# Attention and mixture-of-experts block: routing weights repeated by DMA, silu of the gate in PSUM

### What does this kernel compute?

```python
logits = x @ Wr + br
aff = sigmoid(logits)
top_v, top_i = top_k(aff, 8)
top_w = top_v / (sum(top_v) + 1e-09)
w_full = zeros((T, 32)); w_full[arange(T)[:, None], top_i] = top_w
shared = (silu(x @ Wg_s + bg_s) * (x @ Wu_s + bu_s)) @ Wd_s + bd_s
gate = silu(einsum('th,ehi->eti', x, Wg) + bg[:, None, :])
up = einsum('th,ehi->eti', x, Wu) + bu[:, None, :]
down = einsum('eti,eih->eth', gate * up, Wd) + bd[:, None, :]
routed = einsum('te,eth->th', w_full, down)
x = x + gb * (shared + routed)
```

### What was edited?

The routing weights of a tile are transposed one tile ahead, copied from PSUM to `flat` (32 rows of 512), stored to a tensor in HBM, and read back by eight DMAs with each row repeated over 64 partitions, into four groups `wide` of four pairs each. The matmul with `pick` and all that prepares `pick` are gone. Silu of the gate is written to the two PSUM banks that held the weights; VectorE first multiplies it by `wide`, then (up + bias) by that product. Routing runs for one tile at a time, with the sigmoid once a tile, and several helper steps stand at other units.

```diff
             def spread(t, r):      # on SyncE; new
+                flatten(t, r)
+                for g in range(GROUPS):
+                    wait_apart(sp, attn_in, ATTN_IN, (hidden, (t - 1) * UNITS + GROUP * (g + 1)))
+                    widen(t, g)
+                store(t - 1)
...
+            def flatten(t, r):
+                wait_apart(sp, attn_in, ATTN_IN, (weight_flat, t + 1))
+                sp.dma_start(flat_out[row(t)].rearrange("a g j e t -> (a g j e) t"), flat[:, r, :])\
+                    .then_inc(flat_stored, 16)
+                wait_apart(sp, attn_in, ATTN_IN, (flat_stored, 16 * (t + 1)))
+            def widen(t, g):
+                for e in range(2):
+                    sp.dma_start(wide[g][e * INNER:(e + 1) * INNER, :, :],
+                                 flat_out[row(t), g, :, e, :].broadcast_to([INNER, GROUP, HALF]))\
+                        .then_inc(widened[g], 16)
...
+            flatten(0, 0)
+            sp.wait_ge(score_mm, BLOCKS * BATCH * HEADS)
+            widen(0, 0)
+            widen(0, 1)
+            sp.wait_ge(y_mm, 2 * BATCH)
+            widen(0, 2)
+            widen(0, 3)
...
             def hidden_of(t, p, r):
                 dve.wait_ge(silu_done, g + 1)
+                if p < PAIRS:
+                    if p % GROUP == 0:
+                        wait_apart(dve, ffn_in, FFN_IN, (widened[p // GROUP], 32 * (t + 1)))
+                    dve.tensor_tensor(prod[:, r, :], gs_ps[r], wide[p // GROUP][:, p % GROUP, :], ALU.mult)\
+                        .then_inc(prod_done, 1)
+                    dve.wait_ge(prod_done, t * PAIRS + p + 1)
                 dve.wait_ge(up_mm, g + 1)
...
-                dve.scalar_tensor_tensor(prod[:, r, :], up_ps[r], b2[:, 1, p:p + 1], gs[:, r, :], ALU.add, ALU.mult)\
-                    .then_inc(prod_done, 1)
                 dve.wait_ge(act_split, CREDIT + g - 1)
-                dve.wait_ge(prod_done, t * PAIRS + p + 1)
-                dve.tensor_tensor(hf[:, r, :], prod[:, r, :], weight_ps[r], ALU.mult).then_inc(hidden, 1)
+                dve.scalar_tensor_tensor(hf[:, r, :], up_ps[r], b2[:, 1, p:p + 1], prod[:, r, :], ALU.add, ALU.mult)\
+                    .then_inc(hidden, 1)
...
             def high_weight(t, r, bank=misc_ps):
                 act.wait_ge(weight_turned, t + 1)
-                act.activation(weightT[0:3 * EXPERTS, r, :], bank[0:3 * EXPERTS, :], ACT.Copy).then_inc(weight_high, 1)
+                act.activation(flat[:, r, :], bank[0:EXPERTS, :], ACT.Copy).then_inc(weight_flat, 1)
+                act.activation(weightT[:, r, :], bank[:], ACT.Copy).then_inc(weight_high, 1)
...
             def silu(t, p, r):
-                if p >= 2 or not is_first(t):
+                if p == PAIRS:
                     act.wait_ge(hidden, g - 1)
+                elif p >= 2:
+                    act.wait_ge(prod_done, t * PAIRS + p - 1)
+                elif p == 0 and not is_first(t):
+                    act.wait_ge(prod_done, t * PAIRS)
+                to = prod[:, r, :] if p == PAIRS else gs_ps[r]
                 act.wait_ge(gate_mm, g + 1)
-                act.activation(gs[:, r, :], gate_ps[r][:], ACT.Silu, bias=b2[:, 0, p:p + 1]).then_inc(silu_done, 1)
+                act.activation(to, gate_ps[r][:], ACT.Silu, bias=b2[:, 0, p:p + 1]).then_inc(silu_done, 1)
...
             def up_gate(t, g, p, q, r):
                 if p >= 2 or not is_first(t):
                     pe.wait_ge(hidden, g - 1)
-                if p < PAIRS:
-                    pe.matmul(weight_ps[r], pick[:, p, :], weightT[:, q, :], start=True, stop=True)
                 split3(pe, up_ps[r], hl(w3_hl, 1, p), right).then_inc(up_mm, 1)
...
             def tile_body(b, u, ahead, more=True):      # on TensorE
-                    if ahead and p == 8:
+                    if more and p == 5:
+                        if not is_first(t):
+                            pe.wait_ge(out_done, t)
+                        turn_weights(t + 1, q1)
+                    if ahead and p == 9:
                         turn_x2(t + 2)
-                    if ahead and p == 9:
+                    if ahead and p == 11:
                         logits(t + 2, q)
-                    if more and p == 14:
-                        turn_weights(b + u, q1)
```

More of the change, by code:

```diff
@@ L24 @@
 UNITS = PAIRS + 1
+GROUPS = 4
+GROUP = PAIRS // GROUPS
 LN_EPS = 1e-5
@@ L130, in sem, with f32 @@
             return ctx.enter_context(nc.semaphore(name))
+        def f32(ap):
+            return ap.bitcast(F32)
         x = sb("x", [P, BATCH * BLOCKS, P])
@@ L179, in bass_adaln_attention_moe @@
         top_inv = sb("top_inv", [P, BLOCKS])
-        weight3 = sb("weight3", [P, BLOCKS, 3 * EXPERTS])
         ln_mod = sb("ln_mod", [P, 2])
@@ L190, in bass_adaln_attention_moe @@
         mask = probs[:, 6 * P:7 * P]
-        gs = probs[:, 0:2 * HALF].rearrange("p (r t) -> p r t", r=2)
         prod = probs[:, 2 * HALF:4 * HALF].rearrange("p (r t) -> p r t", r=2)
@@ L199, in bass_adaln_attention_moe @@
         weightT = v_hl[:, 0, :].rearrange("p (r t) -> p r t", r=2)
-        pick_raw = [wq[0:2 * EXPERTS, :, :], wo[0:2 * EXPERTS, :, :]]
-        pick = qT_hl[:, :, :].rearrange("p a (u n) -> p (a u) n", n=P)
+        weight4 = wq
+        flat = probs[0:EXPERTS, 6 * HALF:8 * HALF].rearrange("p (r t) -> p r t", r=2)
+        wide = [f32(part).rearrange("p (j t) -> p j t", j=GROUP) for part in (
+            qT_hl[:, :, :].rearrange("p a t -> p (a t)"), kT_hl[:, :, :].rearrange("p a t -> p (a t)"),
+            wo_hl[:, :, :, :].rearrange("p a h e -> p (a h e)"),
+            arena[:, 6 * UNITS * P:6 * UNITS * P + GROUP * HALF])]
+        flat_out = nc.dram_tensor("flat_out", [BATCH * TILES, GROUPS, GROUP, 2, HALF], F32, kind="Internal").ap()
         turned = [psum("turned0", [P, HALF]), psum("turned1", [P, HALF])]
@@ L214, in bass_adaln_attention_moe @@
         up_ps = [scores[0][:, 0:HALF], scores[0][:, HALF:]]
-        weight_ps = [scores[1][:, 0:HALF], scores[1][:, HALF:]]
+        gs_ps = [scores[1][:, 0:HALF], scores[1][:, HALF:]]
         c_loaded = sem("c_loaded")
@@ L224, in bass_adaln_attention_moe @@
         ffn_in = sem("ffn_in")
-        pick_loaded = sem("pick_loaded")
+        flat_stored = sem("flat_stored")
+        widened = [sem(f"widened{g}") for g in range(GROUPS)]
         stored = sem("stored")
@@ L277, in bass_adaln_attention_moe @@
         bd_split = sem("bd_split")
-        pick_done = sem("pick_done")
         spare_zero = sem("spare_zero")
@@ L293, in bass_adaln_attention_moe @@
         weight_high = sem("weight_high")
+        weight_flat = sem("weight_flat")
         weight_split = sem("weight_split")
@@ L310, in bass_adaln_attention_moe @@
         CREDIT = 2
-        def f32(ap):
-            return ap.bitcast(F32)
         def row(b):
@@ L348, in is_first @@
             return isinstance(t, int) and t == 0
+        ATTN_IN = 16 * 7
         block = ctx.enter_context(nc.Block())
@@ L381, in _, with store, spread @@
                 sp.dma_start(bd3[k * EXPERTS:(k + 1) * EXPERTS, :], bd).then_inc(ffn_in, 16)
[L383 to L386, removed]
             od = out.rearrange("b (n p) e -> p (b n) e", p=P)
-            with sp.Fori(0, BATCH * TILES) as t:
-                sp.wait_ge(out_done, t + 1)
-                sp.dma_start(od[:, bass.ds(t * 4, 4), :], x[:, bass.ds(t * 4, 4), :]).then_inc(stored, 16)
+            def flatten(t, r):
[8 more added lines that the diff above has]
+                        .then_inc(widened[g], 16)
+            def store(t):
+                wait_apart(sp, attn_in, ATTN_IN, (out_done, t + 1))
+                sp.dma_start(od[:, bass.ds(t * 4, 4), :], x[:, bass.ds(t * 4, 4), :]).then_inc(stored, 16)
+            def spread(t, r):
+                flatten(t, r)
[10 more added lines that the diff above has]
+            widen(0, 3)
+            spread(1, 1)
+            with sp.Fori(0, BATCH - 1) as b:
+                spread(b * TILES + 2, 0)
+                spread(b * TILES + 3, 1)
+            store(BATCH * TILES - 1)
             sp.wait_ge(stored, 16 * BATCH * TILES)
-        ATTN_IN = 16 * 7
         FFN_IN = 16 * 16
@@ L523, in _ @@
             heads(BATCH - 1)
-            pool.wait_ge(score_mm, BLOCKS * BATCH * HEADS)
-            pool.memset(f32(pick), 0.0).then_inc(pick_done, 1)
             pool.wait_ge(ffn_in, FFN_IN)
@@ L529, in _ @@
             split_x2(0, 0)
[L530 to L534, removed]
             tile_body(0, 0, True)
@@ L781, in add_br, with tile_blocks, top_eight, choose @@
                 last.then_inc(logit_done, 1)
-            def top_eight(b):
-                wait_apart(dve, ffn_in, FFN_IN, (aff_done, b + 1))
-                for k in range(BLOCKS):
+            def tile_blocks(u):
+                return slice(4 * u, 4 * u + 4)
+            def top_eight(t, u):
+                wait_apart(dve, ffn_in, FFN_IN, (aff_done, t + 1))
+                for k in range(4 * u, 4 * u + 4):
```

(80 more changed lines are left out.)

### Where does the old version spend its time?

One profiled execution on the slowest core, in us unless ns is written; L12 is line 12 of the kernel. 1 busy time (PEld: TensorE's weight loads), 2 busy tenths in 40 slices (PEclk: granted clock), 3 DMA queues, 4 the chain that ended last, 5 costly groups with the idle time before them and its releaser, 6 DMA issues.

```text
span 1072.7 us, 20967 instructions
## 1 busy us (share of the span) xinstructions
PE 1023.2 (95%) x5556; PEld 859.4 (80%) x5556; DVE 816.8 (76%) x2056; ACT 648.3 (60%) x1328; POOL 543.8 (51%) x607
## 2 busy tenths in 40 slices
PE   5999999999999999999999999988999999999997
PEld 4788888888888788888888888767877877777886
DVE  5788887688878688788777888878687677777664
ACT  2666665466666466667556676656565565556554
POOL 4554544545454444554345544426655555555554
PEclk9999999999999999999999999999999999999999
DMA  8000000000000000000000000000000000000000
GB/s 286 2 0 0 0 0 1 1 0 0 0 0 0 0 0 0 0 0 0 0 1 2 0 0 0 20 1 1 1 11 11 1 10 10 0 10 1 11 11 10
DMA packets 12742, 10.75 MB, mean 10 GB/s; under 512 B 2048, under 2 KB 11808, under 8 KB 12320
## 3 DMA queue, kind: packets, MB, share of 16 engines
q1 hardware_dynamic: 12704, 10.30, 3.1%
HBM read 8.20 MB, written 2.10 MB: 10 GB/s over the span
## 4 chain that ended last, share of the span: by engine, by line
PE 76%; DVE 12%; issue 5%; ACT 2%; POOL 2%; DMA 1%; DVEq 0%; SPq 0%; POOLq 0%; ACTq 0%
PE mixed L330 21%; PE turned L1179 11%; PE scores L330 9%; PE turned L330 8%; PE scores L1167 7%; PE scores L1169 6%; PE scores L1168 6%; PE project L330 5%; DVE probs L577 2%; DVE probs L866 2%; PE scores L1326 2%; DVE pT_hl L596 2%; DVE probs L870 1%; POOL pT_hl L504 1%; DVE yT L771 1%
## 5 line engine op out<-in xcount | busy, mean ns | idle before, releaser
L330 PE MATMUL mixed<-pT_hl,v_hl 128*128 128x512 f32 (+3 forms) x1152 | 283.1, 363 | 10.9 <-DVE pT_hl L596 10.9
L962 ACT ACTIVATE pT_hl<-turned 128x512 fp32r<-128x512 f32 (+3 forms) x384 | 183.9, 489 | 118.2 <-PE turned L1179 107.2
L504 POOL TENSOR_TENSOR pT_hl<-probs,pT_hl 128x512 fp32r<-128x512 f32 x136 | 176.0, 1295 | 146.2 <-ACT pT_hl L1058 145.9
L433 POOL TENSOR_SCALAR probs<-probs,rtotal 128x512 f32<-128x512 f32 (+6 forms) x224 | 165.4, 743 | 156.1 <-DVE rtotal L583 154.2
L596 DVE TENSOR_TENSOR pT_hl<-turned,pT_hl 128x512 fp32r<-128x512 f32 (+3 forms) x384 | 206.8, 552 | 18.5 <-ACT pT_hl L962 15.2
L330 PEld LDWEIGHTS mixed<-pT_hl,v_hl 128*128 128x128 f32 x1152 | 185.3, 189 | 41.4 <-DVE pT_hl L596 21.1
L954 ACT ACTIVATE probs<-probs,nmax 128x512 f32<-128x512 f32 (+6 forms) x224 | 160.3, 717 | 34.9 <-DVE nmax L577 34.9
L577 DVE CUSTOM_DVE_ANT_0 probs<-scores,fence 128x512 f32<-128x512 f32 (+6 forms) x224 | 152.3, 684 | 37.7 <-PE scores L1169 36.1
L1179 PE MATMUL turned<-eye,probs 128*128 128x128 f32 x1152 | 175.3, 274 | 1.5 <-issue 1.0
L1179 PEld LDWEIGHTS turned<-eye,probs 128*128 128x128 f32 x1152 | 138.5, 140 | 29.5 <-DVE pT_hl L596 3.5
L866 DVE SCALAR_TENSOR_TENSOR probs<-scores,b,probs 128x512 f32<-128x512 f32 x128 | 95.8, 749 | 81.1 <-PE scores L330 69.4
(11 more groups left out here) (141 smaller groups left out, 1445.0 us busy)
## 6 DMA issues: line engine op xcount, KB each, us to landing
x<-in_L_attn_x_dram SPq DMA_DIRECT2D x4, 512.0 KB, 7.5
out_dram<-x SPq DMA_DIRECT2D x8, 256.0 KB, 2.3
w<-in_L_ffn_Wg_dram SPq DMA_DIRECT2D x1, 1024.0 KB, 7.0
w<-in_L_ffn_Wu_dram SPq DMA_DIRECT2D x1, 1024.0 KB, 7.3
w<-in_L_ffn_Wd_dram SPq DMA_DIRECT2D x1, 1024.0 KB, 9.1
wq<-in_L_attn_Wq_dram SPq DMA_DIRECT2D x1, 512.0 KB, 5.2
peT<-in_pe_dram SPq DMA_DIRECT2D x1, 512.0 KB, 5.4
qT<-in_L_attn_Wo_dram SPq DMA_DIRECT2D x1, 512.0 KB, 6.5
```

The lines of the kernel that those rows point to most:

```text
L330: mm = pe.matmul(to, left[a], right[c], start=first and n == 0, stop=last and n == 2)
L433: pool.tensor_scalar(probs[:, at], probs[:, at], rtotal[:, i:i + 1], 1.0, ALU.mult, ALU.mult)\
L504: pool.tensor_tensor(act_hl[:, LO, z, :], hf[:, r, :], f32(act_hl[:, HI, z, :]), ALU.subtract)\
L962: act.activation(pT_hl[:, HI, s % RING, at], turned[s % 2][:, at], ACT.Copy).then_inc(p_high, 1)
```

### What were the times without the change?

| | us |
|---|---|
| median of 3 runs | 1076.68 |
| lowest, highest | 1074.11, 1076.73 |
| the profiled execution's own time | 1074.5 |
| its span | 1072.7 |
| TensorE matmul busy in the span | 1023.2 (95%) |
| VectorE | 816.8 (76%) |
| ScalarE | 648.3 (60%) |
| GpSimd | 543.8 (51%) |
| mean granted TensorE clock, share of full speed | 0.998 |

### What was expected?

TensorE was taken to set the pace in the FFN stage. Gains of 26 + 1.5 + 6 less costs of 3, 1 and 4 made 25.5 us, so 1051 us, range 1042 to 1062.

### Did it help?

The edit saved 2.6% of the run time.

| | before | changed |
|---|---|---|
| median, us | 1076.20 (4 runs, 1074.11 to 1076.73) | 1047.56 (4 runs, 1046.80 to 1052.46) |
| profiled execution, own time / span | 1074.5 / 1072.7 | 1047.15 / 1045.4 |
| TensorE busy | 1023.2 | 995.9 |
| mean granted clock | 0.998 | 0.997 |

The ratio is 0.9744, 95% interval 0.9723 to 0.9764: 28.6 us faster by the medians. 1051 us was forecast, with a range of 1042 to 1062.

A forecast was written before the change was run, and what follows sets the result against it.

The forecast's parts named there:

- the removal of one matmul start in ten: FFN loop: dropping the weight matmul, 128 x 0.232 = 29.7 us, counted as 26 us in seven tiles plus 1.5 in the first.
- the loop follows at nine starts all through a tile: FFN unit: falls from 2.32 to 2.09 us, VectorE's products staying 0.69 and 0.75 us; seven tiles at full pace give 26 us.
- moving the two transposes: FFN tiles: later x2 and earlier weight transpose recover about 6 of the 5.9 + 3.5 us that TensorE waits there.
- tables and routing: FFN tiles: sigmoid once a tile with two 1.28 us table loads, and routing's VectorE work at units 13 to 16, cost 3 us.
- the extra copy: ScalarE in the FFN stage: the added copy costs 1 us.
- the first tile's load: First FFN tile: store and 512 KB transfer delay the first product from near 723 to about 726 us, costing 4 us with tail.
- The rival by which the repeated reads starve every tile: FFN weight loads: repeated HBM row reads run several times slower, 4 MB over 45 us, near 1100 us; any slower result 0.06.

### Why the prediction came out right, with two terms that were wrong

The forecast was 1051 us, faster by 25.5; measured were 1047.56 us and 28.6. The kernel is faster for two reasons. The weight matmul of each expert pair is gone: with one matmul put back in its place the changed kernel took 1063.55 us, so it is worth 16.0 us. The rest of the change, which above all took away TensorE's waits for the transposes of x2 and of the routing weights, is worth the other 12.1: that kernel stands at 1063.55 against 1075.62 us for the kernel before beside it. By the profiled spans the shares are 16.8 and 10.5. The matmul was not removed alone, so the split holds for this order.

- The prediction priced the removal of one matmul start in ten at 26 us in seven tiles and 1.5 in the first. The mechanism was right and the size was not: 27.5 us forecast, 16.0 measured. Undisturbed units did fall from 2.32 to 2.10 us. But a tile of ten matmuls a unit without any wait takes 41.67 us, which less 16 x 0.232 us is 37.96, and the changed kernel takes 40.16. The faster loop has less room for what the other engines do between units, and gives back 2.2 us in each of tiles 1 to 5. The step that failed is that the loop follows at nine starts all through a tile: it was judged from a unit with nothing else in it.
- Of these 2.2 us, 1.2 are one event: a pair of layer-norm instructions on VectorE took 2.35 us beside GpSimd, instead of 0.59, just ahead of the copy that the change moved to the same unit, and an up product waited 1.17 us for VectorE. With the matmul put back GpSimd's two instructions stood 0.2 us apart, the same pair took 1.23 us, and nothing waited: the shorter unit closed that gap. With the norm one unit later the pair took 0.60 us, the tile 39.00 us and the kernel 1041.28.
- The prediction had moving the two transposes recover 6 us of TensorE's waits, and let tables and routing cost 3 and the extra copy 1. With 4 us for the first tile's load, all that is not the matmul was forecast to lose 2 us; the run with the matmul put back shows that it gains 12.1. This is the second term that was mis-sized. Tiles 1 to 5 fell from 43.64 to 41.67 us each by it, 9.8 us in all: in the kernel before, the tile without a wait for a transpose took 41.90 us, two with one 43.01 and 43.92, two with both 44.68 and 44.69. At ten matmuls a unit, tables, routing and the copy cost nothing that shows: TensorE had no wait in these tiles. The old wait for the x2 transpose had the same origin as the new one: from tile 1 on, where VectorE's pair took 2.35 us TensorE waited 1.1, and where it took 1.16 to 1.22 not at all.
- At nine matmuls the table loads do cost something. With silu in place of the router's sigmoid and no table load for it, a tile was 0.4 us shorter, some 2 us in all, beside the 3 that were counted for tables and routing. A further 0.65 us a tile over 37.96 stays in that kernel; no run took it apart.
- The prediction counted 4 us for the first tile's wait for its weights, and that was near. The first product waited 4.49 us for the DMA, until 723.80 us. With the first two groups filled beforehand TensorE was 3.0 us ahead at the tenth unit; tile 0 as a whole was only 1.46 us shorter, as in that run the granted clock then stood at 0.57 from 741 to 745 us, where the changed kernel had 1.00.
- Not seen ahead: the preparation that the change removed held a GpSimd memset of 1.81 us, beside which a VectorE normalisation on TensorE's path took 2.16 us instead of 0.55. With a like memset put back, it took 2.17 us, and the first gate matmul came 2.0 us later than in the changed kernel, and 1.1 to 2.3 later than in the five other edited kernels.
- The rival by which the repeated reads starve every tile didn't come about: 512 KB landed in 5.8 to 6.6 us.
- That the silu of the gate goes to PSUM is worth little. With it written to SBUF the kernel took 1050.44 us, 2.9 us more, all of it in the first tile, and there only 0.7 us came before a second stretch at the low clock; tiles 1 to 5 took 40.18 against 40.16 us.

So the sum was right by luck: a matmul priced 11.5 us too high stood beside a rest priced 14 us too low. What stays open: tile 0 differs by up to 2 us between kernels that are nearly the same there, and most of that goes with a longer time at TensorE's low clock, in a second stretch or a longer one, which three of the eight traces have. What brings it on in these three, no run took apart, and each kernel has one trace.

### What carries over to other kernels?

A matmul removed from a loop that TensorE paces is worth its start-to-start time only as long as the other engines can hide their side work in the shorter unit; find the wait-free period first, by adding a matmul rather than by taking one away. When an elementwise instruction on VectorE takes two to four times what its twin takes, look at what GpSimd was doing at that moment, and move one of the two by a unit. A right total can hide two wrong terms, so check the terms. And before a difference of 1 or 2 us in one stage is put down to an edit, compare TensorE's granted clock in that stage.

### What did the runs show of the hardware?

- The same two VectorE instructions (128 x 128, SBUF to SBUF) took 0.59, 1.22 or 2.35 us, by how many GpSimd instructions held them up; a normalisation of 640 columns took 0.55 alone and 2.16 us beside a memset. A product of 512 columns with one PSUM operand took 0.68 to 0.69 us in every group; with both operands in SBUF it took up to 1.16 us on the mean of a group.
- A switch of ScalarE's table cost what the load shows and no more. Around the router's sigmoid in the changed kernel (timeline, ScalarE):

```profile
873.23 0.62 ACT L1090 ACTIVATE pT_hl<-probs 128x512 fp32r<-128x512 f32 x1
873.87 1.28 ACT L1106 ACT_TABLE_LOAD   x1
875.16 0.31 ACT L1106 ACTIVATE peT<-peT 128x128 f32<-128x128 f32 x1
875.49 1.28 ACT L1118 ACT_TABLE_LOAD   x1
876.79 0.66 ACT L1118 ACTIVATE scores<-turned,b 128x512 f32<-128x512 f32 x1
```

  The Trainium skill, "ScalarE: Activation LUTs", section "What ACT_TABLE_LOAD costs", gives 1283 ns for the load, as here, and 1380 ns more for a drain. Here the next activation starts 0.02 us after the load, so the measurement stands.
- TensorE's clock dipped around the first matmuls of the FFN, at different places in different kernels. Windows of the changed kernel (us; busy us and instructions of each engine; granted clock; DMA share; GB/s):

```profile
714.00:718.00 4.00, 1.65 (x9) 0.89 (x7) 3.73 (x12) 3.65 (x8) 1.38 (x2) 1.00 0.15 34
718.00:722.00 4.00, 3.82 (x10) 3.04 (x11) 1.31 (x2) 1.77 (x3) 0.90 (x1) 0.57 1.05 230
722.00:726.00 4.00, 2.14 (x10) 1.43 (x9) 2.16 (x4) 1.27 (x3) 0.00 (x0) 1.00 1.06 213
```

  After 1.65 us busy in 4, the clock stood at 0.57 of full speed on the mean of 4 us, and at 0.50, its lower level of 1.2 GHz, from 719 to 721; the first three gate matmuls took 1.58 us instead of 0.94. With the memset put back the clock held through the first gate matmuls and fell near 726 us, in a stretch with 0.73 us busy in 4: 0.77 on the mean from 724 to 728 us, 0.59 from 728 to 734. Where it fell near 741 or 745 us, in two other edits, the units there took 0.8 us more than in the changed kernel, which had 1.00.
